# SyncE's issue order in a fused mixture-of-experts 1x1 convolution: stores and loads between the gates' row write and their broadcast

## What was changed

The piece of work that stored a finished piece and loaded its successor becomes two entries of the list, each with the wait for the residual; the constants that set their places change; and the two broadcasts of a pair get places one chunk apart. Every transfer, its size and all waits of the other engines stay.

```diff
-RESIDUAL_AT = 3.35
-ROWS_AT = 2.2
-ALL_AT = 1.78
+STORE_AT = 4.1
+LOAD_AT = 4.2
+ROWS_AT = 1.7
+ALL_AT = 0.6
...
-            def piece(k):
+            def store_piece(k):
 
                 sp.wait_ge(res_added, last_chunk(k) + 1)
                 store(k)
+
+            def next_load(k):
+
                 if k + X_PIECES < n_pieces:
+                    sp.wait_ge(res_added, last_chunk(k) + 1)
                     load(k + X_PIECES)
...
-            by_step = [(last_chunk(k) + RESIDUAL_AT, piece, k) for k in range(n_pieces)]
+            by_step = []
+            for k in range(n_pieces):
+                by_step += [(last_chunk(k) + STORE_AT, store_piece, k), (last_chunk(k) + LOAD_AT, next_load, k)]
             for n in range(0, n_chunks, 2):
                 by_step += [(n - ROWS_AT, gates_to_rows, n), (n - ALL_AT, gates_to_all, n),
-                            (n - ALL_AT, gates_to_all, n + 1)]
+                            (n + 1 - ALL_AT, gates_to_all, n + 1)]
             for _, issue, k in sorted(by_step, key=lambda at: at[0]):
                 issue(k)
```

## What the kernel has to compute

```python
x_in = _bn_silu_nchw(einsum('bchw,oc->bohw', x, w1), ...)       # 256 -> 128 channels
tokens = x_in.transpose(0, 2, 3, 1).reshape(-1, 128)             # N = 204800 tokens
probs = softmax(tokens @ router_w.T + router_b)                  # 4 experts
topw, topi = top_k(probs, 2); topw = topw / sum(topw)
wd = zeros((N, 4)).at[arange(N)[:, None], topi].set(topw)        # the gates
ye = silu(einsum('nc,eoc->neo', tokens, ew[:, :, :, 1, 1]) * inv + ...)
out_moe = einsum('neo,ne->no', ye, wd)
x_out = _bn_silu_nchw(einsum('bchw,oc->bohw', out_moe, w3), ...) # 128 -> 256 channels
return x_out + x
```

## The kernel as it stood

| what | value |
| --- | --- |
| median of 3 runs | 2917.66 us |
| the profiled execution's own time | 2908.07 us |
| its span | 2906.4 us |
| granted TensorE clock, mean | 0.986 |
| PE busy | 2556.5 us (88%) |
| DVE busy | 2471.2 us (85%) |
| ACT busy | 2475.9 us (85%) |
| POOL busy | 2255.2 us (78%) |
| queue of all the data transfers, share of 16 engines' span | 83.1% |
| first and last start of the first multiply by the gates (DVE L662, acc) | 57.3 and 2890.3 us |

### One profiled run, no edit

How to read it: one execution, slowest core, us unless ns; L and a number is a source line. 1 busy time by engine, 2 the same in 40 slices (tenths; PEclk the granted TensorE clock), 3 DMA queues, 4 the chain that set the end, 5 groups by cost and what they waited for, 6 DMA issues and landing times.

```text
span 2906.4 us, 44535 instructions
## 1 busy us (share of the span) xinstructions
PE 2556.5 (88%) x11209; PEld 1964.2 (68%) x11209; DVE 2471.2 (85%) x4837; ACT 2475.9 (85%) x4403; POOL 2255.2 (78%) x2211
## 2 busy tenths in 40 slices
PE   5989888888888898889898898888888889889987
PEld 4766666666666666667676676666666667666765
DVE  5988888888888888889888888888888888888888
ACT  4988888888888888889888888888888888888887
POOL 4878778777777788778787787777777777777775
PEclk9999999999999999999999999999999999999999
DMA  6888888888888888888888888888888888888887
GB/s 212 283 296 295 300 298 292 291 291 292 299 294 295 299 296 301 301 295 301 292 298 291 301 291 297 290 293 292 294 298 294 296 295 297 294 296 292 291 295 250
DMA packets 243206, 847.70 MB, mean 292 GB/s; under 512 B 23812, under 2 KB 27400, under 8 KB 191752
## 3 DMA queue, kind: packets, MB, share of 16 engines
q1 hardware_dynamic: 242952, 844.86, 83.1%
HBM read 631.79 MB, written 212.99 MB: 291 GB/s over the span
## 4 chain that ended last, share of the span: by engine, by line
DMA 56%; DVE 20%; issue 9%; SPq 8%; PE 3%; ACT 2%; POOL 1%; DVEq 0%; ACTq 0%; POOLq 0%
DMA gates_dram<-weight_T 28%; DMA x_ring<-in_x_dram 23%; DVE acc L674 6%; DMA out_dram<-out_ring 4%; SPq L313 3%; DVE acc L662 3%; DVE ps_y L662 3%; DVE mix_lo L680 3%; SPq L322 2%; DMA gates<-gates_dram 1%; SPq L291 1%; ACT ps_y L496 1%; PE ps_tok L737 1%; DVE tok_lo L651 1%; DVE turned_logits L601 1%
## 5 line engine op out<-in xcount | busy, mean ns | idle before, releaser
L496 ACT ACTIVATE ps_y<-ps_y,shift 128x512 f32<-128x512 f32 x1600 | 1050.3, 688 | 36.4 <-PE ps_y L737 34.1
L423 POOL TENSOR_TENSOR x_lo<-x_ring,x_hi 128x1024 fp32r<-128x1024 f32 x400 | 961.8, 2404 | 20.1 <-ACT x_hi L459 20.0
L431 POOL TENSOR_TENSOR out_ring<-out_ring,x_ring 128x1024 f32<-128x1024 f32 x400 | 957.7, 2394 | 16.8 <-ACT out_ring L514 16.5
L662 DVE TENSOR_TENSOR ps_y<-ps_y,gates 128x512 f32<-128x512 f32 x1200 | 792.2, 691 | 2.3 <-ACT ps_y L496 2.2
L514 ACT ACTIVATE out_ring<-ps_out,shift 128x512 f32<-128x512 f32 x800 | 579.7, 725 | 221.8 <-DMA out_dram<-out_ring 213.7
L737 PE MATMUL ps_y<-tok_hi,wT_hi 128*128 128x512 f32 x1600 | 650.3, 406 | 126.9 <-DVE mix_lo L680 126.0
L737 PE MATMUL ps_y<-tok_lo,wT_hi 128*128 128x512 f32 x1600 | 630.4, 394 | 0.0
L737 PE MATMUL ps_y<-tok_hi,wT_lo 128*128 128x512 f32 x1600 | 630.3, 394 | 0.0
L662 DVE TENSOR_TENSOR acc<-ps_y,gates 128x512 f32<-128x512 f32 x400 | 274.4, 686 | 377.7 <-ACT ps_y L496 345.6
L674 DVE TENSOR_TENSOR acc<-ps_y,acc 128x512 f32<-128x512 f32 x800 | 543.2, 679 | 0.0
L459 ACT ACTIVATE x_hi<-x_ring 128x1024 fp32r<-128x1024 f32 x400 | 433.1, 1083 | 126.4 <-DMA x_ring<-in_x_dram 126.2
(11 more groups left out here) (64 smaller groups left out, 3882.3 us busy)
## 6 DMA issues: line engine op xcount, KB each, us to landing
gates<-gates_dram SPq DMA_DIRECT2D x400, 1024.0 KB, 6.7
x_ring<-in_x_dram SPq DMA_DIRECT2D x320, 640.0 KB, 11.5
out_dram<-out_ring SPq DMA_DIRECT2D x320, 640.0 KB, 9.8
gates_dram<-weight_T SPq DMA_DIRECT2D x800, 4.0 KB
out_ring<-in_L_conv_ew_dram SPq DMA_DIRECT2D x1, 2304.0 KB, 10.6
w_raw<-in_L_conv_w_dram SPq DMA_DIRECT2D x2, 128.0 KB, 11.0
bn_v<-in_L_conv_bn_v_dram SPq DMA_DIRECT2D x1, 0.5 KB
bn_v<-in_L_conv_ebn_v_dram SPq DMA_DIRECT2D x1, 2.0 KB
```

The source lines that it names most:

```text
L423: nc.gpsimd.tensor_tensor(x_lo[:, n % 2], x_ring[:, :, x_place(n)], x_hi[:, n % 2].bitcast(F32), ALU.subtract).then_inc(x_lo_made, 1)
L431: nc.gpsimd.tensor_tensor(out_ring[:, :, out_place(n)], out_ring[:, :, out_place(n)], x_ring[:, :, x_place(n)], ALU.add).then_inc(res_adde ...
L496: nc.scalar.activation(ps_y[:, e], ps_y[:, e], ACT.Silu, bias=shift[:, 1 + e:2 + e])\
L662: nc.vector.tensor_tensor(where, ps_y[:, e], gates[:, n % GATE_SLOTS, e], ALU.mult)\
```

## Measured

Run time went down by 10.1%.

The kernel after takes 2617.8 us, the median of 4 runs (2615.49 to 2641.9); before, 2916.98 us on the same chip. The ratio is 0.8986, 95% interval 0.8939 to 0.9032: 10% faster, 299 us less. The prediction was 2828 us, in a range of 2735 to 2930. The profiled execution of after is the longest of its runs, 2641.9 us with a span of 2640.2, so its shares and waits are read here and not its total.

A forecast was written before the change was run, and what follows sets the result against it. The prediction took the odd broadcast, queued behind the next pair's row write, as the new limit: 6.65 us a chunk against 7.1, 180 us less. Expecting half, 2917.66 - 90 gave about 2828 us, range 2735 to 2930.

The forecast's parts named there:

- The first part of the mechanism: SyncE's order: it stands 6.95 us until the gates' rows land, so a ready store left 6.4 us late and ScalarE waited.
- 340 us of gaps, the most that this change can return: ScalarE's waits, 213.7 us for out_ring and 126.2 us for x, taken as the ceiling on the gain.
- The new limit: After the change, the odd broadcast, standing behind the next pair's row write and needed two steps after the step's first multiply.
- Its size: Odd broadcast's pace: 2T = 6.6 + 6.7, so 6.65 us a chunk against 7.1, 180 us less, near 2738 us.
- I expect half of the 180 us: Gain cut to 90 us, since data queues 83% busy would be about 89% busy and landings sometimes grow.
- the unhalved sum: The full 180 us less over 400 chunks, near 2738 us.
- The rival of slower broadcasts: Broadcasts behind store and load land after 8.4 us: 7.5 us a chunk, about 3078 us, or 2958; slower had chance 0.22.
- about 6.4 us a chunk: TensorE's busy time per chunk, from 2556.5 of 2906.4 us, against 7.1 us taken.

## Afterwards

### Why the prediction was wrong

The main cause of the outcome: before, SyncE stood on a 4 KB row write's landing, 1611.6 us in all, with nothing else issued meanwhile. The row write lay behind everything already in the queue, so a stand lasted until the queue had run empty: about 2.0 us of near-idle DMA engines (a share under a fifth) in each pair of chunks, 318.5 of 2300 us, all of it in a stand or in the 1.5 us behind it. Outside those holes the engines worked at a share of 0.97. So a pair took its transfers, (2300 - 318.5) / 162 = 12.2 us, and the hole, 2.0 us: 14.2 us, twice the 7.10 us a chunk. The queue with its holes set the pace, and the compute engines waited wherever their buffers ran out first. With each broadcast reading rows that had landed long before, so that SyncE had nothing to wait for, and the order as before, the kernel took 2497.56 instead of 2903.16 us. With only a store and a load let through between the row write and both broadcasts, it took 2531.43 us. The page "DMA: Bandwidth & Descriptors" of the Trainium skill (section "Anatomy of one DMA — SWDGE (gpsimd) path") says that DMA engines don't wait on semaphores: a wait happens on the sequencer that issues, before dispatch. The trace agrees: a share of 0.06 and 0.03 in the two microseconds from 1522 to 1524, with a store that had been ready since 1517.80 us.

Point by point:

- The first part of the mechanism was right: SyncE's standing between row write and broadcast held up stores (one left 6.4 us late; 4.15 us in the median before, 0.03 after), and letting them pass is what pays. ScalarE's 340 us of waits for the output ring and for x fell to 1.5 us. The 6.95 us read as the stand is the last row write's own time to landing, from 1516.09; SyncE stood from 1516.38 to 1523.05, 6.7 us there and 8.1 us in the mean.
- "340 us of gaps, the most that this change can return" was wrong as a ceiling on what the standing cost: the change itself returned 299 us, but taking the wait away returned 406. The waits of one engine don't add up to what the queue loses. When the odd broadcast alone was moved, the 213.7 us of waiting for the output ring vanished and the time stayed (2912.37 against 2903.16 us), since 335.6 us of waiting for gates took their place and the queue still ran empty.
- The new limit was named rightly: VectorE needs the odd broadcast two steps after the multiply that begins the step of its issue. After the change 129.9 us of VectorE's idle time ends on a broadcast, 115 of them on an odd one, and issuing the odd one ahead of the next row write removed 81 us (2536.6 against 2617.8 us).
- Its size is the step that failed most, 120 of the 210 us between 2828 and 2618. The prediction took 6.65 us a chunk from an issue 6.6 us into the step and 6.7 us to landing. The 6.7 us to landing was the median over both broadcasts of a pair: by the records of before, the first, at the head of a drained queue, took 4.7 us in the median and the second 8.2. After the change the odd one takes 6.3 us, issued 6.4 us into its step: (6.4 + 6.3) / 2 = 6.35 us a chunk where 6.65 was forecast. The profiled execution shows (2623.3 - 56.2) / 399 = 6.43 us, and it is 24 us longer than the median. The difference is 0.3 x 400 = 120 us.
- The other step that failed was "I expect half of the 180 us", the remaining 90 us, on the ground that queues 83% busy would become 89% busy and land later. The 83% was an average of 0.97 and holes, and the change gained by closing holes. The share rose to 87.7%, and stores landed in 6.5 us instead of 9.8, loads in 7.7 instead of 11.5. Landings did grow for the even broadcasts, from 4.7 to 9.5 us in the median, but those still landed 0.6 us ahead of their use; the odd ones, whose deadline counts, fell from 8.2 to 6.3. The halving cost 90 us of the forecast, and the range's lower end of 2735 us took the unhalved sum for the best case.
- The rival of slower broadcasts (8.4 us to landing behind a store and a load, and a slower kernel) had a true core: the even broadcast, which does stand right behind a store and a load, took 9.5 us, and VectorE's waits for gates rose from 30.8 to 129.9 us. But it put that price on the odd broadcast, whose direct predecessor is the row write, and of the odd ones only 2% took over 8.4 us.

Of the change's two halves, the first carries all the gain. Giving each broadcast its own chunk loses some of it: 2531.43 us with the pair together against 2617.8, because the odd broadcast then stands behind the next pair's row write, which waits for VectorE's turned gates (644.9 us of SyncE's waits). It is that place and not the split: with the split kept and the odd broadcast ahead of the row write, the kernel took 2536.6 us. What is not shown is a stand of the same length with the queue kept full. Late gates are the rival: before, the even broadcast landed only 0.2 us in the median ahead of its multiply, and with the odd one alone moved, 298 of the 335.6 us of waits for gates lay ahead of even chunks. That path holds the same stand, so the stand as the cause doesn't depend on it; how much of its price comes by the empty queue and how much by late gates is argued from the counts above and not shown by a run of its own.

### What to carry to other kernels

When one sequencer issues all transfers, don't let it wait for a small transfer's landing right after issuing it: the wait lasts as long as everything queued ahead, and the queue runs dry. Put ready bulk work between the write and its reader, and order what is issued so that no entry with an early deadline stands behind one with a late release. Judge a DMA queue by its share in stretches of a microsecond, not by the mean: here 83% was full with holes, and an engine's waits understated what filling them returned.

### What the runs showed of the hardware

Some of TensorE's stalls cost more than their length. In the kernel before, TensorE stood idle for 1.95 us ahead of 1507.32 us, and soon after the granted clock fell: 0.70 in the mean from 1507.30 to 1511.00 us, a mixture of its two levels of 2.4 and 1.2 GHz. Windows and then matmuls of that stretch (start us, us):

```profile
1507.30:1511.00 3.70, 3.68 (x12) 2.83 (x12) 1.26 (x3) 2.97 (x5) 0.83 (x1) 0.70 0.61 241
...
1518.00:1522.00 4.00, 4.00 (x21) 3.35 (x20) 3.99 (x9) 4.00 (x8) 3.00 (x4) 1.00 1.01 401
```

```profile
1507.32 0.47 PE L737 MATMUL ps_out<-mix_hi,wT_hi 128*128 128x512 f32 x1 [1.95 <-ACT out_ring L514]
...
1508.32 0.39 PE L737 MATMUL ps_y<-tok_hi,wT_lo 128*128 128x512 f32 x1
1508.55 0.40 PE L737 MATMUL ps_y<-tok_lo,wT_hi 128*128 128x512 f32 x1
1508.79 0.59 PE L737 MATMUL ps_tok<-x_hi,wT_hi 128*128 128x512 f32 x1
1509.17 0.63 PE L737 MATMUL ps_tok<-x_hi,wT_lo 128*128 128x512 f32 x1
1509.60 0.63 PE L737 MATMUL ps_tok<-x_lo,wT_hi 128*128 128x512 f32 x1
```

Starts of equal matmuls lie 0.23 us apart before the fall and 0.43 us in it. From 100 us on, the trace of before has 87 stalls of TensorE over 1.5 us, and 19 of them are followed by such a fall within 5 us. Where such stalls are fewer, so are the falls: the mean granted clock was 0.986 before, 0.993 after and 0.998 with the rows' wait taken away. PE's busy time was 2556.5, 2495.3 and 2447.4 us, for the same 11209 matmuls. By these means the clock explains only a part of that: an estimate from them is 0.014 x 2906.4 = 41 us of clock not granted before and 5 us without the wait, against 109 us of busy time. What the rest is stays open. The prediction's "about 6.4 us a chunk" of TensorE work, 2556.5 / 400, was thus no floor: without the wait it is 2447.4 / 400 = 6.1.

The same 844.86 MB also took the DMA engines' packets less time in the faster kernels: 83.1% of 2906.4 us is 2415 us before, and it is 2415 with the odd broadcast alone moved; 87.7% of 2640.2 is 2315 after, 90.7% of 2537.1 is 2301 with the pair kept together, 91.9% of 2496.2 is 2294 without the wait, and 89.1% of 2530.0 is 2254 with the odd broadcast ahead of the rows. Issuing in a bunch doesn't explain it, as the run without the wait keeps the order of before; the reason is not shown.
